# Edge sums over groups of 500 edges as a whole, with the zeroing of the sums' array begun earlier

### What is the reference?

```python
h = jnp.maximum(_layernorm(x, axis=-1), 0.0)
e = _mlp2(edge_feat, We1, be1, We2, be2)          # 256 -> 512 -> 256, for 5,000 edges
msg = jax.nn.relu(node_feat[src] + e)             # node_feat is h
out_h = jax.ops.segment_sum(msg, dst, num_segments=N_NODES)
```

### What does the change do?

The sums are made over all four tiles of a group: `same` holds, for tile j, its comparison with tiles 0 to j, the products for sum tile i run over j = i..3, and a row is left out when an earlier edge of the whole group has the same dst. The adds of a group are four indirect DMAs with one wait for the group before. The source rows of seven groups, not four, are fetched ahead of the first add, where the ring's slots allow. The zeroing is issued behind the keys of the first two groups, without the wait for weights and features, and the keys of the other groups (two DMAs of 1000 KB) are issued behind the zeroing on the same engine. The lookups of the running counts become pairs of bf16 products (the counts and what rounding left of them), and the second lookup of a group moves between the two sums.

```diff
@@ -456,6 +456,7 @@
...
     RB = 4
+    EARLY = 7
     FIRST = 2 * GE
@@ -473,13 +474,15 @@
...
         above = sb("em_above", [NH, NH])
+        before = sb("em_before", [TE, GE])
         ones = sb("em_ones", [NH, LO])
...
         hot_lo = sb("em_hot_lo", [TE, 2, M, LO], BF16)
-        hot_hi_t = sb("em_hot_hi_t", [NH, 2, S, BE])
-        run = sb("em_run", [NH, 2, S, LO])
+        hot_hi_t = sb("em_hot_hi_t", [NH, 2, S, BE], BF16)
+        run = sb("em_run", [NH, 2, S, LO], BF16)
+        run_rest = sb("em_run_rest", [NH, 2, S, LO], BF16)
         in_block = sb("em_in_block", [TE, 2, M])
@@ -498,9 +501,12 @@
...
         hid = sb("em_hid", [P, 2, HC, GE])
-        earlier = sb("em_earlier", [TE, BE])
-        same = sb("em_same", [TE, 2, G, BE])
-        junk = sb("em_junk", [TE, S, G, BE])
+        earlier = before[:, GE - BE:GE]
+        at_tile = [TE * j * (j + 1) // 2 for j in range(G + 1)]
+        same = sb("em_same", [TE, 2, at_tile[G]])
+        junk = sb("em_junk", [TE, S, G, BE], BF16)
+        junk_g = sb("em_junk_g", [TE, BT, GE], BF16)
+        in_group = sb("em_in_group", [TE, BT])
         skip = sb("em_skip", [TE, 2, G])
@@ -520,7 +526,7 @@
...
         zeroed = sem("zeroed")
-        put = [[sem(f"put{b}{c}") for c in range(NB)] for b in range(RB)]
+        put = [sem(f"put{b}") for b in range(RB)]
         masks_set = sem("masks_set")
@@ -528,6 +534,7 @@
...
         run_ready = sem("run_ready")
+        rest_ready = sem("rest_ready")
         looked_up = sem("looked_up")
@@ -564,13 +571,12 @@
...
                 if part.start == 0:
-                    sp.wait_ge(w2_in, 32)
-                    sp.wait_ge(ef_in[1], 16)
-            sp.wait_ge(zeros_ready, 1)
-            blank = agg0.rearrange("(p r) d -> p (r d)", p=ZP).rearrange("p (z n w) -> p z n w", z=ZN, w=ZW)
-            for z in range(ZN):
-                sp.dma_start(blank[:, z, :, :], zeros.unsqueeze(1).to_broadcast([ZP, N * D // (ZP * ZN * ZW), ZW])) \
-                    .then_inc(zeroed, 16)
+                    sp.wait_ge(zeros_ready, 1)
+                    blank = agg0.rearrange("(p r) d -> p (r d)", p=ZP).rearrange("p (z n w) -> p z n w", z=ZN, w=ZW)
+                    for z in range(ZN):
+                        sp.dma_start(blank[:, z, :, :],
+                                     zeros.unsqueeze(1).to_broadcast([ZP, N * D // (ZP * ZN * ZW), ZW])) \
+                            .then_inc(zeroed, 16)
             sp.wait_ge(zeroed, 16 * ZN)
@@ -582,20 +588,19 @@
...
             pool.memset(K["dst_col"][:, NT:], 0)
-            pool.memset(earlier[:, :], 1.0).then_inc(masks_set, 1)
+            pool.memset(before[:, :], 1.0).then_inc(masks_set, 1)
             pool.memset(above[:, :], 1.0).then_inc(masks_set, 1)
...
             pool.wait_ge(masks_set, 2)
-            pool.affine_select(out=earlier[:, TE:BE], in_=earlier[:, TE:BE], compare_op=ALU.is_gt, fill=0.0,
+            pool.affine_select(out=before[:, GE - TE:GE], in_=before[:, GE - TE:GE], compare_op=ALU.is_gt, fill=0.0,
                                base=0, pattern=[[-1, TE]], channel_multiplier=1).then_inc(const_ready, 1)
...
             for b in range(RB):
-                for c in range(NB):
-                    open_slot(pool, K, put[b][c], 32)
+                open_slot(pool, K, put[b], 16 * G)
 
@@ -607,32 +612,28 @@
...
 
-            def add(t, c):
+            def add(t):
                 b = t.slot(RB)
                 pool.wait_ge(put_idx_ready, t.g + 1)
-                pool.wait_ge(rows_ready, t.g * NB + c + 2)
-                if c == 0:
-                    before = t.ahead(-1)
-                    pool.wait_ge(put[before.slot(RB)][1], before.round(RB) * 32 + 32)
-                else:
-                    pool.wait_ge(put[b][0], t.round(RB) * 32 + 32)
+                pool.wait_ge(rows_ready, t.g * NB + NB + 1)
+                if t.g >= 1:
+                    last = t.ahead(-1)
+                    pool.wait_ge(put[last.slot(RB)], (last.round(RB) + 1) * (16 * G))
                 pool.sem_inc(passed, 1)
-                for j in range(c * BT, (c + 1) * BT):
+                for j in range(G):
                     pool.indirect_dma_start(agg0[:, :], IOA(put_idx[:, b, j:j + 1], 0), rows[:, b, j, :], None,
                                             bounds_check=N - 1, oob_is_err=False,
-                                            compute_op=ALU.add).then_inc(put[b][c], 16)
-
-            for t in steps[0:RB]:
+                                            compute_op=ALU.add).then_inc(put[b], 16)
+
+            for t in steps[0:EARLY]:
                 fetch(t)
...
             for t in steps:
-                add(t, 0)
-                if t.ahead(RB).exists():
-                    fetch(t.ahead(RB))
-                add(t, 1)
+                add(t)
+                if t.ahead(EARLY).exists():
+                    fetch(t.ahead(EARLY))
             for b in range(RB):
-                for c in range(NB):
-                    pool.wait_ge(put[b][c], 32 * (1 + (NG - b + RB - 1) // RB))
+                pool.wait_ge(put[b], (1 + (NG - b + RB - 1) // RB) * (16 * G))
 
@@ -682,6 +683,13 @@
...
 
+            def rest(t, c):
+
+                dve.wait_ge(run_ready, t.g * NB + c + 1)
+                dve.tensor_tensor(run_rest[:, c, :, :].rearrange("h s l -> h (s l)"),
+                                  p_hist[:, :, :].rearrange("h s l -> h (s l)"),
+                                  run[:, c, :, :].rearrange("h s l -> h (s l)"), ALU.subtract).then_inc(rest_ready, 1)
+
             def read(t, c):
@@ -703,23 +711,29 @@
...
                 for j in range(G):
-                    at = t.g * GE + (j // BT) * BE
-                    ins = dve.tensor_scalar(same[:, b, j, :], key_row[0][0:TE, bass.ds(at, BE)],
+                    n = (j + 1) * TE
+                    ins = dve.tensor_scalar(same[:, b, at_tile[j]:at_tile[j] + n],
+                                            key_row[0][0:TE, bass.ds(t.g * GE, n)],
                                             K["dst_f"][:, bass.ds(t.g * G + j, 1)], None, ALU.is_equal)
...
                 for j in range(G):
-                    n = (j % BT + 1) * TE
-                    ins = dve.scalar_tensor_tensor(out=junk[:, 0, j, 0:n], in0=same[:, b, j, 0:n], scalar=1.0,
+                    n, end = (j % BT + 1) * TE, at_tile[j + 1]
+                    ins = dve.scalar_tensor_tensor(out=junk[:, 0, j, 0:n], in0=same[:, b, end - n:end], scalar=1.0,
                                                    in1=earlier[:, BE - n:BE], op0=ALU.mult, op1=ALU.mult,
                                                    accum_out=in_block[:, j // BT, j % BT:j % BT + 1])
+                for j in range(BT, G):
+                    n = (j + 1) * TE
+                    ins = dve.scalar_tensor_tensor(out=junk_g[:, j - BT, 0:n], in0=same[:, b, at_tile[j]:at_tile[j] + n],
+                                                   scalar=1.0, in1=before[:, GE - n:GE], op0=ALU.mult, op1=ALU.mult,
+                                                   accum_out=in_group[:, j - BT:j - BT + 1])
                 ins.then_inc(counted, 1)
                 dve.wait_ge(counted, t.g + 1)
-                dve.tensor_scalar(skip[:, b, :].rearrange("p (c t) -> p c t", c=NB), in_block[:, :, 0:BT], 0.5,
-                                  float(SKIP), ALU.is_gt, ALU.mult).then_inc(skip_ready, 1)
+                dve.tensor_scalar(skip[:, b, 0:BT], in_block[:, 0, 0:BT], 0.5, float(SKIP), ALU.is_gt, ALU.mult)
+                dve.tensor_scalar(skip[:, b, BT:G], in_group[:, :], 0.5, float(SKIP), ALU.is_gt, ALU.mult) \
+                   .then_inc(skip_ready, 1)
                 dve.wait_ge(skip_ready, t.g + 1)
-                for c in range(NB):
-                    dve.wait_ge(put[t.slot(RB)][c], t.round(RB) * 32)
+                dve.wait_ge(put[t.slot(RB)], t.round(RB) * (16 * G))
                 dve.tensor_tensor(put_idx[:, t.slot(RB), :], skip[:, b, :], K["dst_f"][:, bass.ds(t.g * G, G)], ALU.add) \
@@ -743,6 +757,7 @@
...
                     one_hots(t.ahead(1), 0)
+                    rest(t.ahead(1), 0)
                 dve.wait_ge(h_shifted, t.g + 1)
@@ -752,6 +767,7 @@
...
                     one_hots(t.ahead(1), 1)
+                    rest(t.ahead(1), 1)
                     norm.scales(dve, t.ahead(1).g, t.ahead(1).slot(2))
@@ -759,9 +775,11 @@
...
             one_hots(t, 0)
+            rest(t, 0)
             statistics(t)
...
             one_hots(t, 1)
+            rest(t, 1)
             norm.scales(dve, 0, 0)
@@ -823,7 +841,7 @@
...
                 b = t.slot(2)
-                act.wait_ge(put[t.slot(RB)][c], t.round(RB) * 32)
+                act.wait_ge(put[t.slot(RB)], t.round(RB) * (16 * G))
                 act.wait_ge(s_mm, t.g * NB + c + 5)
@@ -871,12 +889,13 @@
...
                 pe.wait_ge(hots_ready, t.g * NB + c + 1)
-                pe.wait_ge(run_ready, t.g * NB + c + 1)
+                pe.wait_ge(rest_ready, t.g * NB + c + 1)
```

(20 more changed lines are left out.)

### What does the profiler show before the change?

One profiled execution on the slowest core, in us unless ns is written; L12 is line 12 of the kernel. 1 busy time (PEld: TensorE's weight loads), 2 busy tenths in 40 slices (PEclk: granted clock), 3 DMA queues, 4 the chain that ended last, 5 costly groups with the idle time before them and its releaser, 6 DMA issues. The chain is left out here.

```text
span 1862.5 us, 18970 instructions
## 1 busy us (share of the span) xinstructions
PE 1321.1 (71%) x5158; PEld 956.1 (51%) x5158; DVE 904.1 (49%) x2546; ACT 531.4 (29%) x1095; POOL 1042.3 (56%) x794
## 2 busy tenths in 40 slices
PE   6939970799989999999936555560798936426652
PEld 4626650466656666666625444440565625425542
DVE  5717760344454444444335444442566677524663
ACT  2413330233323333333212222220444410026300
POOL 6026554787247655500047888887665208866287
PEclk9979995899989999999967777775677765557665
DMA  8963322345434444444133444433222003432044
GB/s 268 262 173 68 66 43 24 119 142 150 145 112 140 137 142 150 143 153 139 69 78 57 60 60 61 60 54 61 59 53 58 23 0 37 46 60 69 8 47 46
DMA packets 176611, 169.63 MB, mean 91 GB/s; under 512 B 111365, under 2 KB 137268, under 8 KB 176564
## 3 DMA queue, kind: packets, MB, share of 16 engines
q0 software_dynamic: 120960, 54.07, 19.0%
q1 hardware_dynamic: 47553, 107.89, 18.7%
q10 hardware_dynamic: 8051, 7.14, 1.3%
HBM read 84.12 MB, written 88.01 MB: 92 GB/s over the span
## 5 line engine op out<-in xcount | busy, mean ns | idle before, releaser
L1182 PE MATMUL nn_p_o<-nn_w,nn_hid 128*128 128x256 f32 x1248 | 281.8, 384 | 9.6 <-ACT nn_hid L1115 9.6
L1164 PE MATMUL nn_p_h<-nn_h_t,nn_w 128*128 128x512 f32 (+1 forms) x640 | 278.4, 588 | 0.9 <-DVE nn_h_t L1076 0.9
L1182 PEld LDWEIGHTS nn_p_o<-nn_w,nn_hid 128*128 128x128 f32 x1248 | 235.5, 191 | 48.6 <-issue 16.8
L2043 POOL DMA_INDIRECT out_x<-a_rows,a_idx x80 | 174.6, 2182 | 77.2 <-issue 76.0
L1164 PEld LDWEIGHTS nn_p_h<-nn_h_t,nn_w 128*128 128x128 f32 x640 | 121.3, 191 | 135.3 <-issue 133.3
L1283 POOL DMA_INDIRECT out_x<-rl_rows,rl_put_idx x80 | 159.8, 1998 | 29.1 <-issue 27.4
L621 POOL DMA_INDIRECT agg<-em_rows,em_put_idx x40 | 80.0, 2000 | 167.2 <-issue 157.0
L1536 POOL DMA_INDIRECT as_x<-out_x,as_idx x80 | 112.4, 1405 | 65.0 <-issue 34.7
L119 POOL DMA_DIRECT2D token<-ident x20 | 11.1, 560 | 214.5 <-POOLq L85 142.7
L374 POOL DMA_INDIRECT rec_by_node<-rc_c_out,rc_c_idx x80 | 95.6, 1195 | 56.1 <-POOL rc_c_idx L368 38.7
L1091 DVE TENSOR_TENSOR nn_x<-nn_x,nn_p_o 128x512 f32<-128x512 f32 x80 | 54.9, 688 | 145.8 <-PE nn_p_o L1182 141.6
(11 more groups left out here) (253 smaller groups left out, 2568.7 us busy)
## 6 DMA issues: line engine op xcount, KB each, us to landing
agg<-nn_x SPq DMA_DIRECT2D x5, 4000.0 KB, 47.1
nn_x<-in_x SPq DMA_DIRECT2D x39, 512.0 KB, 5.2
nn_agg<-agg SPq DMA_DIRECT2D x39, 512.0 KB, 6.8
x_by_node<-nn_x SPq DMA_DIRECT2D x39, 512.0 KB, 3.0
out_x<-nn_x SPq DMA_DIRECT2D x39, 512.0 KB, 7.3
em_ef_t<-in_edge_attr_t ACTq DMA_DIRECT2D x10, 500.0 KB, 7.6
rc_got<-node_table,rc_idx POOLq DMA_INDIRECT x80, 3.5
rec_by_node<-rc_c_out,rc_c_idx POOLq DMA_INDIRECT x80, 4.2
```

The costliest lines, as they stand in the source:

```text
L1164: mm = pe.matmul(p_h[k][:, 0:n], w1[:, c, k * P:(k + 1) * P], h_t[:, b, c, 0:n], start=(c == 0), stop=(c == DC - 1))
L1182: mm = pe.matmul(p_o[c][:, jj, :], hid[:, b, k, j * P:(j + 1) * P], w2[:, k, :], start=(k == 0), stop=(k == HC - 1))
L2043: pool.indirect_dma_start(out[:, :], IOA(idx[:, b, j:j + 1], 0), rows[:, b, j, :], None, bounds_check=N - 1, oob_is_err=False, compute_op= ...
```

### What were the times without the change?

| | us |
|---|---|
| median of 3 runs | 1865.31 |
| the profiled execution | 1864.58 |
| its span | 1862.5 |
| PE busy | 1321.1 |
| DVE busy | 904.1 |
| ACT busy | 531.4 |
| POOL busy | 1042.3 |

### What was expected?

Zeroing, then adds, bound the edge stage; changed, TensorE sets the pace: 117 + 3.5 + 8.4 x 21.4 + 4 is 304, adds issued by 314 against 324, plus 1 to 2 us elsewhere: 1853 us, between 1822 and 1867.

### Did it help?

New time over old: 0.9897, so faster.

The kernel with the change takes 1845.91 us (median of 5 runs, 1839.51 to 1850.94) against 1865.31 us before (5 runs, 1859.78 to 1868.94). The ratio is 0.9897, with a 95% interval of 0.9863 to 0.9931: it is faster by about 1.0%.

The account below looks back on a forecast made before the run.

Parts of the forecast that it names:

- The adds were the tail, and four with one wait end that.: Edge stage: a group's adds take some 14 us instead of 18 to 22, so TensorE sets the pace.
- The keys of the other groups stand behind the zeroing, land near 117 us, and VectorE stops before the second group's messages are done.: Edge stage, one in-order queue: keys of groups 2 to 9 land near 117 us, stopping VectorE in the second group.
- The early zeroing can win only about 9 us.: Start of the edge stage: early zeroing wins only what transfers left idle before 33 us, about 9 us.
- some 40 us would be won without it: Edge stage: if the queue let the keys pass the zeroing, some 40 us would be won instead of 10.
- TensorE at 21.4 us a group, 4 us for a slow restart, the last adds issued by 314 us.: Edge stage after the keys land: 8.4 groups at 21.4 us, 4 us restart; last adds by 314 us against 324.
- 16 us saved on the lookups and 20 us more for the sums over ten groups: TensorE's edge-stage work: lookups, 39.5 us, fall by perhaps 16; sums, 29.9 us, grow some 20 with ten products a group.
- The next stage starts with TensorE less cold, 1 to 2 us.: Stage after the edge stage: it may start with TensorE less cold, worth 1 to 2 us.

### Why was the prediction right, and where it missed?

The main cause of the 1.0%: the adds to the array of sums no longer trail behind TensorE. With the group-wide sums and adds alone, the zeroing left where it was and the lookups in float32, the kernel took 1820.5 us against 1860.1, and TensorE was done with the sums at 270.7 us, as before (271.4); the adds were over at 281.6 us instead of 323.8. These 42 us are that kernel's gain: 41.9 us between the profiled spans, 39.6 us between the medians. In the kernel with the whole change the adds were over at 301.7 us, 22 us sooner than before, and the span was 25 us shorter. Fetching seven groups' rows ahead, with the adds still in twos, gained nothing (1863.96 against 1860.44 us). The early zeroing, with the keys issued behind it, gives back part of it: with the old order of the transfers put back in the changed kernel, it took 1815.4 us instead of 1845.9, 30 us by the medians and 25 us by the ratios to the kernel before (0.9762 and 0.9897).

Point by point:

- *The adds were the tail, and four with one wait end that.* Right. The forecast was some 14 us a group; the last two groups' adds begin 14.0 us apart after the change (278.62 and 292.58 us).
- *The keys of the other groups stand behind the zeroing, land near 117 us, and VectorE stops before the second group's messages are done.* Right: VectorE waited 59.8 us and went on at 114.0 us. The Trainium skill says, in "DMA: Bandwidth & Descriptors", section "Queues, rings and completion order", that on each transfer engine descriptors are taken in ring order; by that the keys' transfers begin behind those of the zeroing, though the section adds that a later one may finish its write first. The trace agrees with the order: the zeroing was done by 109.0 us and the keys by 114.0. But most of the delay lay ahead of the ring: SyncE reached the keys' DMAs only at 82.3 us, held up in issuing the zeroing.
- *The early zeroing can win only about 9 us.* This step failed. The zeroing was done 12.7 us earlier (109.0 instead of 121.7 us), but no add used it, since the first one came at 138.5 us, 15.7 us later than before; GpSimd stood in a fetch that waited for the group that VectorE had not finished. The prediction had the stop on the keys in its sum, and said that some 40 us would be won without it; with the keys issued ahead, 51 us were won (1808.8 against 1860.1 us). What it did not do is to set the early zeroing, with the stop that comes with it, against the old order: there the runs show a loss of 25 to 30 us, which its sum carried without naming it.
- *TensorE at 21.4 us a group, 4 us for a slow restart, the last adds issued by 314 us.* Sized too long: 20.56 us a group over 8.4 groups is 7 us less, the keys came 3 us sooner, and the restart cost 1.7 us (22.24 us from the first lookup after the stop, at a granted clock of 0.58 in the window from 100 to 125 us, to the same lookup of the next group, where later groups take 20.56). The adds were over at 301.7 us. In this execution that is 12 us sooner than forecast; the median of 1845.9 us is 7 us below the 1853 forecast. The two terms behind the 21.4, 16 us saved on the lookups and 20 us more for the sums over ten groups, would turn the 21.60 us of before into 22.0 and not into 21.4. The saving was right (1.7 us a group); the sums were the term that was sized too large, for they cost 0.67 us a group and not 2 (22.27 us a group with the group-wide sums and float32 lookups, 21.60 before). In the busy times they grew by 16.7 us, but TensorE's wait for ScalarE's rows, 8.2 us over the ten groups before, fell to 0.8 us: another lookup now stands between a group's two sums.
- *The next stage starts with TensorE less cold, 1 to 2 us.* Not shown, and its first products do not look like it: in both kernels the granted clock is 0.50 in the 10 us from the stage's first load, and the first two rows of products last about the same (1.97 and 9.39 us before, 1.97 and 9.31 us after). From its first load of the sums to the end of the span the rest took 1527.4 us instead of 1530.5, 3.1 us less; one execution each, so this is not told from the spread of the runs.

So the adds and the stop on the keys were foreseen, and the sizes on the path erred to the long side. That the forecast came within 7 us of the median owes something to luck: with the 22.0 us a group that its own terms give, it would have been 5 us later.

The small gain was thus the sum of two larger terms of opposite sign: about 2.2% won by the group-wide adds and about 0.2% by the cheaper lookups (0.9762 and 0.9782 with and without them, with overlapping intervals), about 1.4% lost to the order of the transfers. These parts depend on each other: the same early zeroing in the kernel before, with the adds still in twos, gained 0.3% (1856.1 against 1860.1 us), since there the adds and not TensorE ended the stage. With the keys issued ahead of the zeroing and all else as changed, the kernel took 1808.8 us, 0.9717 of the kernel before.

### What carries over to other kernels?

When a large transfer is begun earlier, list what the same engine issues behind it and who waits for that: 2 MB of keys behind 20.5 MB of zeros cost more than the zeros gained, and issuing the small, needed-soon transfer first made the changed kernel some 1.8% faster (0.9717 of the kernel before, against 0.9897). A chain of transfers that each wait for the one before was paid per wait here (some 5 us each), so put as many as are independent behind one wait. Where a change has parts, add up each part's own sum before the total, and ask what ends the stage once the other parts are in: a gain of 1% was one of over 2% and a loss of over 1%.

### What did the runs show of the hardware?

- Issuing a large transfer can hold the engine that issues it for most of the transfer's time. SyncE's five 4 MB DMAs took 78.44 us to issue, of the 105 us until the zeroing was done (66.55 to 85.97 us in the other kernels), and the key DMA behind them 14.14 us, where the same DMA took 0.66 us when it was issued ahead of them. The Trainium skill's "DMA: Bandwidth & Descriptors", section "Issuing engines are not separate DMA queues", calls the issue time usually small relative to the DMA itself; for these it was not, and the measurement decides.
- Beginning the zeroing 11.5 us earlier did not end it earlier when the keys went ahead of it (125.8 us, against 123.7 us when it began at 16.6). In both kernels the busy share of the transfer engines was 0.87 to 1.01 in each window of 25 us from 25 to 100 us, for zeros, keys, features and gathered rows together. The zeroing ended early (109 us, and 100 us in the kernel before with the zeroing moved) only where the work that needs the other transfers stood still. That sharing is the reason is argued from these windows; no run took the other transfers away.
- An add that waits for the landing of the one before leaves GpSimd idle about 5 us each time (4.94 us before the last group of four after the change, 4.86 us before the last pair of the kernel before), whether two or four DMAs stand behind the wait. The Trainium skill's "DMA: Bandwidth & Descriptors", section "Rules for kernel authors", asks for this wait because an accumulating transfer reads its destination and writes it later; no run here took it away.
